# Conv-attention and a top-2 expert layer on one core: another order around the routing, paired centrings, and a first expert product from copied weights

**Trace summary.** One profiled execution on the slowest core, in us unless ns is written; L12 is line 12 of the kernel. 1 busy time (PEld: TensorE's weight loads), 2 busy tenths in 40 slices (PEclk: granted clock), 3 DMA queues, 4 the chain that ended last, 5 costly groups with the idle time before them and its releaser, 6 DMA issues.

```text
span 111.8 us, 2262 instructions
## 1 busy us (share of the span) xinstructions
PE 93.1 (83%) x755; PEld 49.5 (44%) x755; DVE 70.8 (63%) x258; ACT 47.9 (43%) x82; POOL 32.2 (29%) x77
## 2 busy tenths in 40 slices
PE   5988998998999999979882998559999999988300
PEld 2335697897273367759420263122242333333100
DVE  0299999944789788699939008625175283669840
ACT  0008055275521021228358290997887779230000
POOL 5000040000040000044247492078270640573400
PEclk9999999999999999999999999999999999999985
DMA  3999993000000000000700706134000043036255
GB/s 63 315 413 401 321 359 102 0 0 0 0 6 0 0 0 6 0 0 22 169 9 22 169 0 161 27 86 101 0 6 0 0 107 87 0 81 150 51 126 155
DMA packets 6314, 9.82 MB, mean 88 GB/s; under 512 B 928, under 2 KB 3232, under 8 KB 6304
## 3 DMA queue, kind: packets, MB, share of 16 engines
q1 hardware_dynamic: 4784, 6.77, 22.3%
q10 hardware_dynamic: 1520, 2.92, 7.9%
HBM read 5.49 MB, written 2.10 MB: 68 GB/s over the span
## 4 chain that ended last, share of the span: by engine, by line
PE 58%; DVE 15%; DMA 9%; ACT 6%; issue 5%; SPq 2%; ACTq 1%; DVEq 1%
PE pC L1177 12%; DMA cst<-consts_dram 6%; PE pC L938 5%; PE pA L950 4%; PE pA L889 3%; PE pB L879 3%; PE pS L879 3%; DVE UF L663 3%; PE pB L1153 2%; ACT SQ L394 2%; PE pM L980 2%; DMA ST<-LO 2%; PE pC L1169 2%; PE pA L1153 2%; ACT U L279 2%
## 5 line engine op out<-in xcount | busy, mean ns | idle before, releaser
L445 POOL TENSOR_TENSOR LO<-UF,HI 128x512 f16<-128x512 f32 x8 | 9.2, 1156 | 23.9 <-ACT HI L313 23.0
L1177 PE MATMUL pC<-H,w2g 128*64 128x512 f32 x64 | 15.9, 602 | 0.0
L562 DVE BATCH_NORM_STATS2 bst<-XT 128x6 f32<-128x128 f32 x32 | 7.1, 281 | 5.0 <-DMA XT<-x_tok_dram 5.0
L1055 PE MATMUL pM<-wz 128*128 128x512 bf16 x25 | 8.0, 485 | 1.3 <-POOL wz L438 1.3
L381 ACT ACTIVATE H<-pA,b1s 128x1024 f32<-128x1024 f32 x6 | 6.7, 1114 | 5.3 <-DVE b1s L799 2.9
L229 POOL TENSOR_TENSOR XT<-XT,T 128x512 f32<-128x512 f32 x6 | 7.5, 1268 | 4.0 <-DVE XT L841 4.0
L451 POOL TENSOR_TENSOR w1hl<-SQ,w1hl 128x512 f16<-128x512 f32 x2 | 2.3, 1161 | 22.0 <-ACT SQ L302 22.0
L817 DVE TENSOR_SCALAR U<-pC,c,wsm 128x512 f32<-128x512 f32 x8 | 6.2, 800 | 2.5 <-ACT SQ L394 1.6
L630 DVE BATCH_NORM_STATS2 bst<-pA 128x6 f32<-128x128 f32 x32 | 6.9, 282 | 0.6 <-PE pA L950 0.5
L461 POOL COPY w1g<-w1hl 128x256 f16 x14 | 5.1, 399 | 7.3 <-issue 5.2
L394 ACT ACTIVATE SQ<-pC,c 128x512 f32<-128x512 f32 x8 | 5.4, 689 | 3.8 <-PE pC L1177 3.0
(11 more groups left out here) (218 smaller groups left out, 187.7 us busy)
## 6 DMA issues: line engine op xcount, KB each, us to landing
out_dram<-XT SPq DMA_DIRECT2D x14, 128.0 KB, 2.4
XT<-x_tok_dram SPq DMA_DIRECT2D x2, 512.0 KB, 9.1
X<-x_cha_dram SPq DMA_DIRECT2D x8, 128.0 KB, 9.9
X<-x_cha_dram ACTq DMA_DIRECT2D x8, 128.0 KB, 10.4
ST<-HI SPq DMA_DIRECT2D x8, 128.0 KB, 2.4
ST<-LO SPq DMA_DIRECT2D x8, 128.0 KB, 2.4
XT<-x_tok_dram SPq DMA_DIRECT2D x2, 256.0 KB, 4.6
XT<-x_tok_dram ACTq DMA_DIRECT2D x2, 256.0 KB, 4.8
```

Of the source, the lines that this page charges most:

```text
L445: nc.gpsimd.tensor_tensor(LO[:, p, cols], UF[:, p, cols], HI[:, p, cols], ALU.subtract).then_inc(s["lo"], 1)
L562: return nc.vector.bn_stats(bst[:, p, j, :], XT[:, p, j * P:(j + 1) * P].rearrange("p (b c) -> p c b", b=2))
L1055: mm(pM[:, :], wz[:, 0:P], wz[:, :], start=True, stop=True)
L1177: last = mm(half(y_ps[:, b * HALF:(b + 1) * HALF], h), w2g[:, p % 2, b, k, :], H[:, step % 2, b, h * HALF:(h + 1) * HALF], start=False, st ...
```

**Timings so far.**

| what | value |
|---|---|
| time, median of 3 runs | 115.08 us |
| time of the profiled execution | 113.6 us |
| its span in the trace | 111.8 us |
| TensorE matmul busy | 93.1 us (83%) |
| VectorE busy | 70.8 us (63%) |
| ScalarE busy | 47.9 us (43%) |
| GpSimd busy | 32.2 us (29%) |
| granted TensorE clock, mean | 0.984 of full speed |
| chain that ended last | TensorE 58%, VectorE 15%, DMA 9%, ScalarE 6%, issue 5% |

**Computes.**

```python
# block 1: channel attention on a layer norm over channels
qkv = Wqkv @ xf + bqkv                      # (192, 1024) a batch
attn = softmax(q @ k.T)                     # 8 heads, 8 x 8 each
x = x + Wout @ (attn @ v) + bout
# block 2: mixture of experts on the normed tokens, f = ln_t(t)
logits = mean(f, axis=tokens) @ Wr + br     # one routing decision a batch
r = softmax(logits); load = r.sum(batches) * 1024
scale = where(load > capacity, capacity / load, 1)
r = softmax(r * scale)
top_w, top_i = top_k(r, 2); top_w = softmax(top_w)
y = sum over the 2 experts e of top_w[e] * (gelu(f @ W1[e] + b1[e]) @ W2[e] + b2[e])
t = t + layer_norm(y + f, gamma, beta)
```

**Patch.** Both halves of W1 are centred in one place (on the two row halves of TensorE), and W2 is centred in the place where the second half of W1 was, also on two row halves; their DMA is split into four. ScalarE's splitting of W1's second half and its copy of `w2c` move forward with them. The first expert product of the first pair is computed by `up`, as all others, from copied weights and from `HI` and `LO`, and no longer from `ST` by `first_up`; ScalarE copies the weights of batch 0's first expert, GpSimd the other three of the pair. VectorE takes `normal2` of the third pair ahead of that of batch 3, and that of the fourth pair behind the bias sums; TensorE takes both `down` of step 1 ahead of `up` of step 2, and `spread2` of the fourth pair behind that. The six `keep_awake` matmuls are dropped.

```diff
             act.dma_start(cst[:, :], consts).then_inc(s_cst, 16)
-            act.dma_start(w12_sb[:, :], w12).then_inc(s_w12, 16)
+            for part, done in ((0, s_w1), (1, s_w2)):
+                for h in range(2):
+                    act.dma_start(w12_sb[h * C:(h + 1) * C, part * HALF:(part + 1) * HALF],
+                                  w12[part * C:(part + 1) * C, h * HALF:(h + 1) * HALF]).then_inc(done, 16)
...
             evac_u(0)
+            split_w1(1)
             evac_u(1)
...
             softmax_exp(1)
-            split_w1(1)
+            act.wait_ge(s["w2p"], 1)
+            for h in range(2):
+                nc.scalar.copy(w2c[:, h * HALF // 2:(h + 1) * HALF // 2], ps_w2[h]).then_inc(s["w2v"], 1)
...
             for p in range(NP):
                 evac_scores(p)
-            act.wait_ge(s["w2p"], 1)
-            nc.scalar.copy(w2c[:, :], ps_w2).then_inc(s["w2v"], 1)
...
             nc.scalar.activation(gtab[:, :], w("bout"), ACT.Gelu)
+            act.wait_ge(s["top"], 1)
+            first = {(0, 0): nc.scalar.value_load(i8[0:1, 0, 0:1], min_val=0, max_val=E - 1)}
+            act.wait_ge(s["w1h"], 2)
+            act.wait_ge(s["w1l"], 2)
+            nc.scalar.copy(w1g[:, 0, 0, 0, :, :], w1hl[:, bass.ds(first[0, 0], 1), :, :]).then_inc(s["w1g_first"], 1)
...
             def load_experts(p):
-                pool.wait_ge(s["top"], 2)
+                pool.wait_ge(s["top"], min(p + 1, 3))
...
+            pool.wait_ge(s["a_sb"], 1)
             low_w1(0)
             low_w1(1)
...
-            for b in range(2):
-                experts[1][b] = load_expert(0, 1, b)
-                gather_w1(0, 1, b, experts[1][b])
-            for b in range(2):
-                experts[0][b] = load_expert(0, 0, b)
+            for k, b in ((0, 1), (1, 0), (1, 1)):
+                experts[k][b] = load_expert(0, k, b)
+                gather_w1(0, k, b, experts[k][b])
+            experts[0][0] = load_expert(0, 0, 0)
             low(1, 0)
             pool.wait_ge(s["wkd"], 1)
             gather_w2(0, experts)
+            experts = load_experts(1)
             low(1, 1)
-            gather_w2(1, load_experts(1))
+            gather_w2(1, experts)
...
+            normal2(2, 0)
             dve.wait_ge(s["half_tanh"], 1)
             nc.vector.tensor_scalar(wk[:, :, 0], rsm[:, 7, :], -0.5, 0.5, ALU.mult, ALU.add)
             nc.vector.tensor_scalar(wk[:, :, 1], rsm[:, 7, :], 0.5, 0.5, ALU.mult, ALU.add).then_inc(s["wkd"], 1)
 
+            normal2(2, 1)
+            indices(2)
+            indices(3).then_inc(s["top"], 1)
             normal2(1, 1)
-            for i in range(2, B):
+            for i in range(4, B):
                 last = indices(i)
             last.then_inc(s["top"], 1)
-            for p in range(2, NP):
-                for b in range(2):
-                    normal2(p, b)
-            dve.wait_ge(s["top"], 2)
+            dve.wait_ge(s["top"], 3)
...
             nc.vector.reduce_sum(c2[:, :], be(hb[:, 0, :]), AX_X).then_inc(s["c2d"], 1)
+            normal2(3, 0)
+            normal2(3, 1)
...
-            def centre_w1(h):
-                pe.wait_ge(s_w12, 16)
-                mm(ps_w1[h], cf("cend", 0, C), w12_sb[0:C, h * HALF:(h + 1) * HALF], start=True,
-                   stop=True).then_inc(s["w1p"], 1)
+            def centre_w1():
+
+                pe.wait_ge(s_w1, 32)
+                pe.wait_ge(s["wcv"], 1)
+                for h in range(2):
+                    mm(ps_w1[h], half(cf("cend"), h), half(w12_sb[:, 0:HALF], h), start=True,
+                       stop=True).then_inc(s["w1p"], 1)
...
-                for e in range(E):
-                    last = mm(ps_w2[:, e * C:(e + 1) * C], w12_sb[C:P, e * F:(e + 1) * F], cf("cend", C, P)[:, 0:C],
-                              start=True, stop=True)
+                for e in range(E // 2):
+                    for h in range(2):
+                        last = mm(ps_w2[h][:, e * C:(e + 1) * C], half(w12_sb[:, HALF + e * F:HALF + (e + 1) * F], h),
+                                  half(cf("cend"), h)[:, 0:C], start=True, stop=True)
...
             gram(0)
-            centre_w1(0)
+            centre_w1()
...
             conv(0, 1)
-            centre_w1(1)
+            centre_w2()
             conv(1, 0)
...
             scores(3)
-            centre_w2()
             turn_scores(3)
...
-            pe.wait_ge(s["lgm"], 2)
-            keep_awake(6)
-
             pe.wait_ge(s["w1h"], 2)
             pe.wait_ge(s["w1l"], 2)
 
-            def first_up(b):
-
-                pe.wait_ge(s["top"], 1)
-                expert = nc.tensor.value_load(i8[0:1, b, 0:1], min_val=0, max_val=E - 1)
-                if b == 0:
-                    pe.wait_ge(s_st[0], 64)
-                for a in range(2):
-                    for h in range(2):
-                        cols = slice(h * HALF, (h + 1) * HALF)
-                        last = mm(h_ps[b][:, cols], w1hl[:, bass.ds(expert, 1), a, :], ST[:, b, cols],
-                                  start=(a == 0), stop=(a == 1))
-                last.then_inc(s["mm1"], 1)
-
             def up(step, b):
                 p, k = step // TOP, step % TOP
-                pe.wait_ge(s["w1g"], 2 * step + b - 1)
-                pe.wait_ge(s["gelu"], 2 * (step - 1) + b + 1)
+                if step == 0 and b == 0:
+                    pe.wait_ge(s["w1g_first"], 1)
+                else:
+                    pe.wait_ge(s["w1g"], 2 * step + b)
+                if step >= 1:
+                    pe.wait_ge(s["gelu"], 2 * (step - 1) + b + 1)
...
             for b in range(2):
-                first_up(b)
+                up(0, b)
             up(1, 0)
             residual3(0)
             down(0, 0)
             up(1, 1)
             down(0, 1)
 
-            for step in range(2, TOP * NP + 4):
+            for b in range(2):
+                down(1, b)
+            for b in range(2):
+                up(2, b)
+            for b in range(2):
+                spread2(3, b)
+
+            for step in range(3, TOP * NP + 4):
                 q, odd = (step - 5) // TOP, step % TOP
                 if step < TOP * NP:
                     for b in range(2):
                         up(step, b)
-                if step == TOP:
-                    for b in range(2):
-                        spread2(3, b)
```

More of the change, by code:

```diff
@@ L191, in build_program @@
         ps_w1 = [pM[:, :], pB[:, HALF:N]]
-        ps_w2 = pB[:, HALF:N]
+        ps_w2 = [pM[:, 0:HALF // 2], pB[:, HALF:HALF + HALF // 2]]
         ps_st, ps_sc = pM, [pS, pB]
@@ L197, in build_program @@
         ps_lg = [pM, pA[:, 0:HALF]]
-        s_cst, s_cstb, s_wsm, s_w12 = sem("s_cst"), sem("s_cstb"), sem("s_wsm"), sem("s_w12")
+        s_cst, s_cstb, s_wsm, s_w1, s_w2 = sem("s_cst"), sem("s_cstb"), sem("s_wsm"), sem("s_w1"), sem("s_w2")
+        s_uf = [sem(f"s_uf{i}") for i in range(B)]
         s_xt = [sem(f"s_xt{p}") for p in range(NP)]
@@ L208, in build_program @@
         names = ("ones wz iota onesm brzz brz wrz wrd w1f wcp wcv bvz bvd gram gs tb u p1 p1s s_ps sms exs a_sb b1 b1s mt mts "
-                 "cbs conv t st sr w1p w1h w1l w2p w2v pow1 tt bt sc red2 pow2 rb uf hi lo lgm lg lr rexp1 rexp2 "
-                 "half_tanh rx1 rx2 rx3 wkd top w1g "
+                 "cbs conv t st sr w1p w1h w1l w2p w2v pow1 tt bt sc red2 pow2 rb hi lo lgm lg lr rexp1 rexp2 "
+                 "half_tanh rx1 rx2 rx3 wkd top w1g_first w1g "
                  "g2 b1d c2d mm1 gelu mm2 zs sq3 row3 rw3 mom3 red3 pow3 s3 rt3 rr3 rb3 vv tbeta dve pool").split()
@@ L310, in round_hi @@
             def round_hi(p, b):
-                act.wait_ge(s["uf"], 2 * p + b + 1)
+                act.wait_ge(s_uf[2 * p + b], 1)
                 cols = slice(b * HALF, (b + 1) * HALF)
@@ L365, in first_expert @@
             def first_expert(k, b):
-                act.wait_ge(s["top"], 1)
-                return nc.scalar.value_load(i8[0:1, b, k:k + 1], min_val=0, max_val=E - 1)
+                if (k, b) not in first:
+                    first[k, b] = nc.scalar.value_load(i8[0:1, b, k:k + 1], min_val=0, max_val=E - 1)
+                return first[k, b]
             def gelu_bias(p, k, b):
@@ L496, in _ @@
             pool.wait_ge(s["w1l"], 2)
-            pool.wait_ge(s["w2v"], 1)
+            pool.wait_ge(s["w2v"], 2)
             experts = [[0, 0], [0, 0]]
-            for b in range(2):
-                experts[1][b] = load_expert(0, 1, b)
-                gather_w1(0, 1, b, experts[1][b])
-            for b in range(2):
-                experts[0][b] = load_expert(0, 0, b)
+            for k, b in ((0, 1), (1, 0), (1, 1)):
+                experts[k][b] = load_expert(0, k, b)
+                gather_w1(0, k, b, experts[k][b])
+            experts[0][0] = load_expert(0, 0, 0)
             low(1, 0)
@@ L662, in normal2 @@
                 cols = slice(b * HALF, (b + 1) * HALF)
```

(35 more changed lines are left out.)

**Estimate beforehand.** Around the routing the kernel was taken as bound by latencies, not a full engine. Of nested gains the last, 4.8 us, counts; less 0.5 us taken back, 115.08 - 4.3 gives 110.8 us, range 108.6 to 113.8.

**After the run.** Change in run time: -4.2%.

| | before | after |
|---|---|---|
| median of 10 executions | 115.27 us | 109.38 us |
| lowest and highest | 113.6 to 116.93 us | 109.25 to 110.97 us |
| profiled execution, its time | 113.6 us | 109.27 us |
| its span | 111.8 us | 107.5 us |

The ratio is 0.9575 with an interval of 0.9523 to 0.9627: 4.3% faster. The executions of the kernel before lie in groups near 113.7, 115.3 and 116.9 us, eight of the changed kernel's ten at 109.25 to 109.56 and two at 110.95 and 110.97; the ratio leaves out those over 1.5% above a kernel's fastest, and the first trace of before is one of the fastest group. The two traces therefore differ by 4.3 us, the medians by 5.9 us. Both numbers need an explanation.

The account below looks back on a forecast made before the run.

Parts of the forecast that it names:

- The first squares: Squares for the last norm, ahead of the pair loop: start at 68 instead of 72.85 us; 4.8 us reaches the loop.
- the gains are nested: From routing to pair loop: gains are not added; only the last, 4.8 us, reaches the loop, which keeps nearly all.
- The third step's Gelu: On ScalarE: bias sums freed from the fourth pair's activations let it start at 64 to 65, not 69.81 us.
- The scales 0.6 us sooner: Ahead of the routing: with W2's centring moved into the convolution, scales and routing come some 0.6 us sooner.
- The first product near 54.4: First expert product: waits for ScalarE's register load and copy, not the DMA; starts near 54.4, 1.6 us sooner.
- The residual near 57.8: First residual: third pair's activations come before the other indices, so it starts near 57.8, about 3.5 us sooner.
- 0.5 us taken back: On ScalarE: three more DMA issues and new waits of its in-order queue may cost 0.5 us.
- the forecast's 4.3 us: Whole kernel: net gain subtracted from 115.08 us, after 4.8 us reaching the pair loop and 0.5 us taken back.
- strongest counter-case: TensorE's clock falls to 1.2 GHz in gaps without keep-awake matmuls: about 115.5 us; within 2% had chance 0.19.

**Why the prediction was right.**

The forecast was 110.8 us (108.6 to 113.8), faster; measured were 109.38 against 115.27 us.

**The main cause** is the shorter way from the routing to the loop over the pairs, of which two reorderings on VectorE carry nearly all:

- The bias sums of the experts are made ahead of the fourth pair's normalised activations. They had stood behind two operations that wait for scales from TensorE, and ScalarE's Gelu of the third step, with all that stands behind it in ScalarE's in-order queue, waited for the sums until 69.81 us; now it starts at 64.79. With this order alone put back into the changed kernel, it took 115.09 us (113.19 at its best). With it alone put into the kernel before, that one fell from 115.34 to 112.31 us (1.4 us below its fastest executions, near 113.7).
- The third pair's activations, whose scales occupy the bank of the first residual, are made ahead of the other indices and of the second pair's second half. The residual starts at 58.98 instead of 61.31. With this alone put back, the kernel took 113.67 us, 4.3 us more, of which 1.9 us is the later start; the rest, by its trace, is matmuls at the lower clock behind it.

The two are links of one chain, so their prices (3.8 us at best and 4.3 with the clock's part) overlap and don't add. Two more parts of the change were left out one at a time: with TensorE's order of the third step as before, the kernel took 109.72 us, 0.3 more; with the first product from the restacked copy 109.86, 0.5 more. The centrings, the dropped keep-awake matmuls and GpSimd's order were not run alone.

**The first squares, put at 68 instead of 72.85 us, the step that set the forecast: right, and 0.5 us too early.** They stand at 68.53, 4.32 us sooner and not 4.85, and the loop kept it to the end (4.34). The forecast's reading that the gains are nested and only the last of them counts was borne out. The third step's Gelu, put at 64 to 65, stands at 64.79.

**The scales 0.6 us sooner, with the W2 centring out of the way: 0.40 measured.** VectorE's first normalisation starts at 47.13 instead of 47.53. By the middle of the routing nothing of it was left: ScalarE's weight copy stands ahead of the routing's tanh, and VectorE's operation behind the tanh starts at 54.79 as against 54.75. The run with the first product from the restacked copy had the tanh at 53.93 instead of 54.50. What the centring is worth by itself was not run.

**The first product near 54.4 and 1.6 us sooner, as it waits for ScalarE's copy and no longer for the DMA: 54.85, 1.14 us.** The wait is the one named; the size mattered little. With the product computed from the restacked copy, two of four executions took the same 109.4 us and the others 110.3; in the one of these that was traced the clock fell after TensorE had waited 2.03 us for the DMA.

**The residual near 57.8, 3.5 us sooner: 58.98, 2.33 us.** Most of the missing 1.2 us is, by the trace, that the last operation of the routing on VectorE took 1.09 us instead of 0.17 while GpSimd's subtraction ran; the third pair's activations stand behind it. No run took this operation out of the subtraction's way alone.

**0.5 us taken back by three more DMA issues and queue waits: about 0.1.** ScalarE's issuing ended at 10.74 instead of 8.86 us, but the convolution started at 27.72 instead of 27.61; the queue waits were already in the 68.53. So it is partly luck that the forecast's 4.3 us are those of the traces: 0.5 us too much for the squares, and a deduction of 0.5 us that was hardly there.

**Where it fell short: the clock.** The forecast took 4.3 us, read from rows of an execution of 113.6 us, from a median of 115.08; from the 113.6 it would have come to 109.3, and the changed kernel's traced execution took 109.27. And it saw the clock as a danger to the changed kernel only, which in its strongest counter-case was to lose all of the gain (115.5 us); by the granted clocks it fell in more executions of the kernel before. In the second trace of the kernel before, of 115.48 us, TensorE's clock fell to the 1.2 GHz level after the 2.06 us without work ahead of the first residual, and cost 1.6 us there; in the changed kernel the waits in this stretch are 1.21, 0.75 and 1.08 us long, and its clock stayed at 1.00 there in the trace. The 4.3 us of the traces and these 1.6 make the 5.9 us between the medians. The danger was real for the changed kernel too: two of its ten executions took 110.95 and 110.97 us, with a mean granted clock of 0.959 and 0.960 against 0.969 to 0.984 in the others. Neither these nor the executions of the kernel before near 116.9 us were traced, so where they lose their time is open, and so is what the keep-awake matmuls would have changed.

The Trainium skill, in "TensorE: Matmul & The Clock Gate", section "HAM oscillation — how this bites in real kernels", describes waits for data between short bursts of matmuls that put the array back to the lower clock. The five traces here in which the clock fell ahead of the last stretch agree in kind: it fell in or after waits of 2.02 to 3.23 us. But only two of the waits ended with a DMA's landing, two with a VectorE and one with a ScalarE operation, and most are shorter than those that the section draws; for this kernel the measured waits decide. That the same wait of 2.06 us was followed by a fall in one execution of the kernel before and not in another, these traces show as well.

**What to carry to other kernels.**

In an in-order queue, look not for the busiest engine but for work that others wait for (here small sums) standing behind an operation that itself waits for a third engine; moving it was worth more than a faster first product. Before pricing a change, look at the spread of the executions and trace a slower one: a wait of some 2 us on TensorE can cost most of its length again in clock (1.6 us behind 2.06 here), and a change that shortens the wait can take both. Gains that follow each other on one chain are to be followed to the last one and counted once.

**What the hardware showed that was not expected.**

**A small VectorE operation waits for a whole GpSimd one.** In the changed kernel's timeline:

```profile
56.36 1.15 POOL L456 TENSOR_TENSOR LO<-UF,HI 128x512 f16<-128x512 f32 x1 [0.21 <-issue]
56.44 1.09 DVE L783 SCALAR_TENSOR_TENSOR rsm<-rx,rsm 128x8 f32<-128x8 f32 x1
```

It starts 0.08 us after GpSimd's subtraction and ends with it (57.53 and 57.51). Where it began ahead of the subtraction (56.11 against 56.30, in the run with the first product from the restacked copy) it took 0.17 us. The Trainium skill, in "SBUF — State Buffer", section "SBUF: two separate sides", says that VectorE and GpSimd share a pair of ports as an exclusive lock, held for the whole instruction, which a VectorE operation with two SBUF inputs needs as well; the two rows agree. No run moved the subtraction alone.

**The clock's fall isn't tied to the length of the wait alone.** Waits of 2.02, 2.03, 2.82 and 3.23 us in four kernels and one of the two waits of 2.06 us in the kernel before were followed by a granted clock of 0.50 for some us; the other one didn't, and no wait of the changed kernel's trace ahead of the last stretch did. At that clock four `down` matmuls took 1.91 to 1.95 us in place of 1.02 to 1.05.
